# Output projection in the middle of the FFN iteration, its sum and statistics beside the seventh FFN bank

## The chip, the cores and the metric

The kernel runs on the eight cores of one Trainium2 chip. Each core holds one batch element of 8192 rows by 1024 and runs the same program; no core waits for another. The metric is the device time in microseconds of the slowest core. The engines are TensorE (PE; its weight loads are PEld), VectorE (DVE), ScalarE (ACT), GpSimd (POOL) and SyncE (SP), which here only issues DMAs. Each engine works through its own instruction list in order, and semaphores carry the dependences between them.

## The reference, cut to what matters

```
x = x + layernorm(attention(layernorm(x)))      # attention over the 16 heads of a row block, then @ Wo.T + bo
x = x + layernorm(ffn(layernorm(x)))
ffn(x): h = bitlinear(x, w1, b1); h = gelu(h); return bitlinear(h, w2, b2)
bitlinear(x, w, b):
    n = rmsnorm(x)                                # x * rsqrt(mean(x*x) + eps)
    s = 127 / max(|n|) ; q = round(n * s) / s     # one scale for a row
    wq = ternary weights with one scale for the matrix
    return q @ wq.T + b
```

The width is 1024, the hidden width of the FFN 4096. The scale of a row of the second bitlinear needs both the largest |h| of the row after gelu and the mean of its squares, over all 4096 columns.

## The kernel before, in words

A first stage computes the layernorm, the QKV projection and the attention of 64 tiles of 128 rows, prepares the ternary weights, and leaves the attention's output in DRAM (`oscr`). The second stage, which the change touches, runs over the same 64 tiles in a loop `for it in range(nt + 3)` that is written out once for each engine; the order of each engine's work is the order of the calls there. In one iteration four tiles are in flight:

- `b = it`: first FFN product. `pH` has three banks of 512 columns; for each of eight chunks `ch` PE runs 8 matmuls of 512 columns (L505) into bank n % 3. DVE takes the bank out with scale and bias into `hb` (`h_evac`, L833), ACT applies gelu in place (L666), DVE takes the largest |h| of the chunk (`g_max`, L838). PE may fill a bank only when the chunk three earlier has been taken out (semaphore `hE`). After the eighth gelu and two other steps, ACT squares all of `hb` and sums it (L679), and POOL makes `rg` out of the sum (L358, L360).
- `q = it - 1`: `g_quant` on DVE (L843 to L855) turns `hb` of the previous iteration into integers `gq`. Its second instruction (L846) waits for `rg`. `g_turn` (L862) transposes it, SP moves it by 16 DMAs into `gT`, and ACT centres it in four pieces (`center_g`, L610) after gelus 4 to 7.
- `c = it - 2`: second FFN product, 8 chunks of 8 matmuls (L519) into `pF`, each behind the chunk of L505 of the same number. `a = it - 3`: `f_evac` (L762 to L768) takes `pF` out with its statistics, `out_row` (L783 to L788) finishes the row tile.
- `y = it + 1`: `z_row` and `z_stats` (L794 to L803) form the first residual from `yb`; ACT's `abs_z` (L614) then overwrites `yb` with absolute values, `u_quant` (L807 to L823) makes `uq`, PE transposes it at the end of the iteration (`turn_u`, L452), and ACT puts it into `uT` (`evac_u`, L604), which the first matmul of the next iteration needs (semaphore `gXE`).
- `y + 1 = it + 2`: `proj_y` (L440), the output projection, 16 matmuls into `pY`, is the last thing that PE does in the iteration. Its result is taken out by `y_add` (L774 to L779: the sum with the bias into `yb` and its statistics) at the start of the next iteration, behind `f_evac` and ahead of `g_quant`.

So ACT's order at the end of an iteration is gelu 7, `center_g(3)`, `evac_u`, square; DVE's order across the border of two iterations is `h_evac(7)`, `g_max(6)`, `g_max(7)`, `f_evac`, `y_add`, `g_quant`, `h_evac(0)`, `g_turn`, `out_row`, `h_evac(1)`, `g_max(0)`, `z_row`, `z_stats`, `h_evac(2)`, and so on to `h_evac(5)`, `g_max(4)`, `u_quant`, `h_evac(6)`, `g_max(5)`, `h_evac(7)`. `y_add` waits for `yR` (the projection) and for `aZ` (`abs_z` of the tile before has read and rewritten `yb`); `proj_y` waits for its input tile (`oL`) and for `yE` (the `y_add` of the tile before has read `pY`).

Of the kernel before, what the change touches and what calls it, by code (L numbers as in the profile page):

```python
# [38 lines left out]
def build_program(nst=NST, mean_slot=MEAN_SLOT):  # L39
    s_len = 512 * nst  # L40
    nt = 4 * nst
# [27 lines left out]
    with ExitStack() as ctx:  # L69
# [108 lines left out]
        def fills_to(it):  # L178
            return min(max(it + 1, 0), nt)
# [182 lines left out]
        def tensor_prog(t):  # L362
# [71 lines left out]
            def proj_y(y):  # L434
                t.wait_ge(SM["oL%d" % (y % 3)], 16 * (y // 3 + 1))
                if y >= 1:
                    t.wait_ge(SM["yE"], y)
                for half in range(2):
                    for et in range(8):
                        ins = t.matmul(pY[:, 512 * half:512 * half + 512], ol[y % 3][:, et, :],  # L440
                                       wo[:, et, 512 * half:512 * half + 512],
                                       start=(et == 0), stop=(et == 7))
                ins.then_inc(SM["yR"], 1)

            def turn_u(y):
                t.wait_ge(SM["uR"], y + 1)
                if y == 0:
                    t.wait_ge(SM["ihL"], 16)
                if fill[0]:
                    t.wait_ge(SM["gXE"], fill[0])  # L450
                for k in range(8):
                    ins = t.transpose(pG[:, k, :], uq[:, 128 * k:128 * k + 128], idh[:])  # L452
                ins.then_inc(SM["gX"], 1)
                fill[0] += 1
# [38 lines left out]
            for it in range(nt + 3):  # L493
                y, b, c, q = it + 1, it, it - 2, it - 1
                for ch in range(8):
                    if 0 <= b < nt:
                        if ch == 0:
                            t.wait_ge(SM["gXE"], fills_to(it))
                            if b == 0:
                                t.wait_ge(SM["w1L"], 16)  # L500
                        n = 8 * b + ch
                        if n >= 3:
                            t.wait_ge(SM["hE"], n - 2)
                        for et in range(8):
                            ins = t.matmul(pH[:, n % 3, :], uT[b % 2][:, et, :],  # L505
                                           w1[:, et, 512 * ch:512 * ch + 512],
                                           start=(et == 0), stop=(et == 7))
                        ins.then_inc(SM["hR"], 1)
                    if 0 <= c < nt:
                        if ch == 0:  # L510
                            t.wait_ge(SM["gQ"], 4 * c + 4)
                            if c == 0:
                                t.wait_ge(SM["w2L"], 16)
                                t.wait_ge(SM["oE"], nt)
                            if c >= 1:
                                t.wait_ge(SM["fE"], c)
                        for kt in range(4 * ch, 4 * ch + 4):
                            for half in range(2):
                                ins = t.matmul(pF[:, 512 * half:512 * half + 512], gT[c % 2][:, :, kt],  # L519
                                               w2[:, kt, 512 * half:512 * half + 512],  # L520
                                               start=(kt == 0), stop=(kt == 31))
                        if ch == 7:
                            ins.then_inc(SM["fR"], 1)
                if it >= 2 and y < nt:
                    turn_u(y)
                if y + 1 < nt:
                    proj_y(y + 1)
                if it < 2:
                    turn_u(y)

# [150 lines left out]
        def vector_prog(v):  # L681
# [74 lines left out]
            def f_evac(a):  # L756
                v.wait_ge(SM["fR"], a + 1)
                if a == 0:
                    v.wait_ge(SM["b2L"], 16)
                if a >= 2:  # L760
                    v.wait_ge(SM["oSt%d" % (a % 2)], 16 * (a // 2))
                v.scalar_tensor_tensor(fb[a % 2][:], pF[:], k2[a % 6][:, 0:1], b2b[:],  # L762
                                       ALU.mult, ALU.add).then_inc(SM["fE"], 1)
                v.wait_ge(SM["fE"], a + 1)
                own.done(v.bn_stats(bnf[:, 0:6], fb[a % 2][:, 0:512]))
                own.done(v.bn_stats(bnf[:, 6:12], fb[a % 2][:, 512:1024]))
                own.wait()
                v.bn_aggr(mvf[a % 2][:], bnf[:]).then_inc(SM["dF"], 1)  # L768

            def y_add(y):  # L770
                v.wait_ge(SM["yR"], y + 1)
                if y >= 1:
                    v.wait_ge(SM["aZ"], y)
                v.tensor_tensor(yb[:], pY[:], bob[:], ALU.add).then_inc(SM["yE"], 1)  # L774
                v.wait_ge(SM["yE"], y + 1)
                own.done(v.bn_stats(bny[:, 0:6], yb[:, 0:512]))
                own.done(v.bn_stats(bny[:, 6:12], yb[:, 512:1024]))
                own.wait()
                v.bn_aggr(mvy[y % 2][:], bny[:]).then_inc(SM["dY"], 1)  # L779
# [25 lines left out]
            def u_quant(y):  # L805
                v.wait_ge(SM["aZ"], y + 1)
                own.done(v.tensor_reduce(amx[:], yb[:], AX, ALU.max))  # L807
                own.wait()
                v.wait_ge(SM["pRz"], y + 1)
                own.done(v.tensor_scalar(mcl[:], amx[:], ra[y % 2][:, 0:1], 1e-5, ALU.mult, ALU.max))  # L810
                own.wait()
                own.done(v.reciprocal(rcl[:], mcl[:]))
                own.done(v.tensor_scalar(k1[y % 2][:], mcl[:], wm127[:, 0:1], None, ALU.mult))
                own.wait()
                own.done(v.scalar_tensor_tensor(cca[:], ra[y % 2][:], 127.0, rcl[:], ALU.mult, ALU.mult))
                own.wait()
                own.done(v.scalar_tensor_tensor(ccb[:], mvz[y % 2][:, 0:1], -1.0, cca[:], ALU.mult, ALU.mult))
                own.wait()
                own.done(v.tensor_scalar(ccb[:], ccb[:], MAGIC, None, ALU.add))
                own.wait()  # L820
                if y >= 1:
                    v.wait_ge(SM["gX"], y)
                v.tensor_scalar(uq[:], zb[y % 5][:], cca[:, 0:1], ccb[:, 0:1],  # L823
                                ALU.mult, ALU.add).then_inc(SM["uR"], 1)
# [16 lines left out]
            def g_quant(b):  # L841
                own.wait()
                own.done(v.tensor_reduce(gmx[:], gm[:], AX, ALU.max))  # L843
                own.wait()
                v.wait_ge(SM["pRg"], b + 1)
                own.done(v.tensor_scalar(gcl[:], gmx[:], rg[b % 2][:, 0:1], 1e-5, ALU.mult, ALU.max))  # L846
                own.wait()
                own.done(v.reciprocal(grc[:], gcl[:]))
                own.done(v.tensor_scalar(k2[b % 6][:], gcl[:], wm127[:, 1:2], None, ALU.mult))
                own.wait()  # L850
                own.done(v.scalar_tensor_tensor(gca[:], rg[b % 2][:], 127.0, grc[:], ALU.mult, ALU.mult))  # L851
                own.wait()
                if b >= 1:
                    v.wait_ge(SM["gqT"], b)
                v.tensor_scalar(gq[:], hb[:], gca[:, 0:1], MAGIC, ALU.mult, ALU.add).then_inc(SM["gR"], 1)  # L855
# [56 lines left out]
            for it in range(nt + 3):  # L912
                a, b, y = it - 3, it, it + 1
                if 0 <= a < nt:
                    f_evac(a)
                if 2 <= y < nt:
                    y_add(y)
                if 0 <= it - 1 < nt:
                    g_quant(it - 1)
                if 0 <= b < nt:  # L920
                    h_evac(b, 0)
                if 0 <= it - 1 < nt:
                    g_turn(it - 1)
                if 0 <= a < nt:
                    out_row(a)
                if 0 <= b < nt:
                    h_evac(b, 1)
                    g_max(b, 0)
                if y < nt:
                    z_row(y)  # L930
                    z_stats(y)
                for c in range(2, 8):
                    if 0 <= b < nt:
                        h_evac(b, c)
                        g_max(b, c - 1)
                    if c == 5 and y < nt:
                        u_quant(y)
                if 0 <= b < nt:
                    g_max(b, 7)

# [41 lines left out]
```

## Time and profile before

| | us |
|---|---|
| device time, median of 3 runs | 3102.87 |
| lowest, highest | 3044.84, 3112.92 |
| the profiled execution's own time | 3043.79 |
| its span, slowest core | 3042.2 |
| spans of the eight cores | 3026.7 to 3042.2 |
| mean granted TensorE clock, eight cores | 0.984 to 0.988 |

| engine | busy us | share of the span |
|---|---|---|
| PE | 2830.7 | 93% |
| DVE | 2586.0 | 85% |
| ACT | 1639.1 | 54% |
| POOL | 514.8 | 17% |

The busy share is an average over both stages. The second stage begins near 897 us and fills the rest of the span; a stage with a loop is best read from the time that one iteration takes, and from the waits that stand in it.

### The profile page before, as it was taken

The numbers are of one execution on the slowest core, as the hardware profiler recorded it, in microseconds if no ns is written. First come the engines' busy times: TensorE is split into PE (matmuls) and PEld (weight loads), VectorE is DVE, ScalarE is ACT, GpSimd is POOL, SyncE is SP. The second block draws the span as 40 slices with busy tenths as digits, with TensorE's granted clock in tenths as the row PEclk, the third lists the DMA queues.
The fourth block names the chain that finished last, engine by engine and source line by source line (L and its number), as shares of the span: only waits on it lengthen the run. The fifth ranks groups of instructions, "written<-read, shape, count | busy, mean of one in ns | idle before, by whom it ended". The sixth has DMA issues, their size and how long they took to land.

```text
span 3042.2 us, 55373 instructions; the slowest of 8 cores (3026.7 to 3042.2 us)
## 1 busy us (share of the span) xinstructions
PE 2830.7 (93%) x18246; PEld 1500.1 (49%) x18434; DVE 2586.0 (85%) x4096; ACT 1639.1 (54%) x1942; POOL 514.8 (17%) x1088
## 2 busy tenths in 40 slices
PE   3999999999868999999999999999999999999996
PEld 1444444444434555555555555555555555555553
DVE  2688788888678999999999999999999899999984
ACT  2788798999764344344444444434434434434432
POOL 2111111111001111211211211211111111121110
PEclk9999999999979999999999999999999999999998
DMA  9798877777773222222222222222222222222212
GB/s 164 193 230 230 214 186 199 196 206 189 173 223 84 66 75 78 65 77 77 66 76 74 70 74 74 72 72 77 72 70 76 74 68 74 79 66 76 74 44 55
DMA packets 332380, 335.13 MB, mean 110 GB/s; under 512 B 231872, under 2 KB 246208, under 8 KB 329664
## 3 DMA queue, kind: packets, MB, share of 16 engines
q1 hardware_dynamic: 280720, 217.74, 27.0%
q10 hardware_dynamic: 27648, 75.51, 9.0%
q0 software_dynamic: 23728, 38.32, 5.9%
q8 instruction: 151, 2.47, 0.4%
q14 instruction: 133, 1.09, 0.1%
HBM read 197.21 MB, written 75.50 MB: 90 GB/s over the span
## 4 chain that ended last, share of the span: by engine, by line
DVE 47%; PE 27%; issue 16%; ACT 5%; DMA 2%; DVEq 2%; SPq 0%; POOL 0%; another core or an unknown queue 0%; ACTq 0%; POOLq 0%
PE pj L389 14%; DVE gsq L862 7%; PE pj L400 7%; DVE gm L838 5%; DVE hb L833 5%; DVE gq L855 5%; DVE sv L807 3%; DVE zb L795 2%; DVE fb L785 2%; DVE fb L762 2%; DVE yb L774 2%; PE pF L519 1%; DVE bnz L800 1%; ACT gT L610 1%; ACT hb L666 1%
## 5 line engine op out<-in xcount | busy, mean ns | idle before, releaser
L505 PE MATMUL pH<-w,uT 128*128 128x512 fp8e4 x4096 | 972.3, 381 | 73.7 <-DVE hb L833 64.5
L519 PE MATMUL pF<-w,gT 128*128 128x512 fp8e4 x4096 | 969.7, 380 | 12.4 <-ACT gT L610 10.4
L666 ACT ACTIVATE hb<-hb 128x512 f32<-128x512 f32 x512 | 320.1, 625 | 1159.2 <-DVE hb L833 1159.2
L519 PEld LDWEIGHTS pF<-w,gT 128*128 128x128 bf16 x4096 | 586.8, 143 | 337.6 <-issue 19.7
L505 PEld LDWEIGHTS pH<-w,uT 128*128 128x128 bf16 x4096 | 392.8, 98 | 570.4 <-issue 134.2
L389 PE MATMUL pj<-tT,wq 128*128 128x512 bf16 x1929 | 463.1, 384 | 26.8 <-issue 13.1
L833 DVE SCALAR_TENSOR_TENSOR hb<-pH,two,b1b 128x512 f32<-128x512 f32 x512 | 379.4, 741 | 21.9 <-PE pH L505 14.7
L838 DVE TENSOR_REDUCE gm<-hb 128x1 f32<-128x512 f32 x512 | 346.3, 676 | 35.0 <-ACT hb L666 34.7
L389 PEld LDWEIGHTS pj<-tT,wq 128*128 128x128 bf16 x2048 | 189.6, 99 | 226.2 <-issue 24.1
L610 ACT ACTIVATE gT<-gT,mmag 128x1024 bf16<-128x1024 f16 x256 | 290.3, 1134 | 17.0 <-DMA gT<-gsq 17.0
L400 PE MATMUL pj<-wq,tT 128*128 128x512 bf16 x1019 | 235.9, 384 | 11.9 <-DMA wq<-wqT 7.6
L862 DVE STREAM_TRANSPOSE gsq<-gq 128x2048 f32<-128x2048 f32 x64 | 238.2, 3722 | 0.4 <-DVE gq L855 0.4
L679 ACT ACTIVATE gsq<-hb 128x4096 bf16<-128x4096 f32 x64 | 230.8, 3606 | 0.0
L440 PE MATMUL pY<-wo,ol 128*128 128x512 bf16 x960 | 219.1, 381 | 3.9 <-DVE sc L725 0.3
L742 DVE STREAM_TRANSPOSE pT<-pn 32x512 bf16<-32x512 bf16 x256 | 179.9, 703 | 14.4 <-DVE pn L736 11.7
L358 POOL TENSOR_SCALAR pts<-two 128x1 f32<-128x1 f32 x64 | 12.3, 193 | 927.1 <-ACT gsq L679 927.1
L400 PEld LDWEIGHTS pj<-wq,tT 128*128 128x128 bf16 x1024 | 100.7, 99 | 136.8 <-issue 21.1
L855 DVE TENSOR_SCALAR gq<-hb,sv 128x4096 f16<-128x4096 f32 x64 | 150.6, 2353 | 11.6 <-DVE sv L851 11.5
L715 DVE TENSOR_TENSOR vn<-pj,bvb 128x512 bf16<-128x512 f32 x128 | 88.3, 691 | 81.1 <-PE pj L400 80.5
L440 PEld LDWEIGHTS pY<-wo,ol 128*128 128x128 bf16 x1024 | 97.9, 98 | 107.9 <-issue 2.6
L341 POOL TENSOR_TENSOR two<-pts,nhalf 128x1 f32<-128x1 f32 x64 | 138.7, 2167 | 9.8 <-POOL pts L339 0.4
L343 POOL TENSOR_SCALAR pts<-mvz 128x1 f32<-128x1 f32 x64 | 14.3, 223 | 705.9 <-DVE mvz L803 705.9
(97 smaller groups left out, 2899.7 us busy)
## 6 DMA issues: line engine op xcount, KB each, us to landing
gT<-gsq SPq DMA_DIRECT2D x1024, 64.0 KB, 2.0
wst<-w1T ACTq DMA_DIRECT2D x64, 512.0 KB, 6.6
wst<-w2T ACTq DMA_DIRECT2D x64, 512.0 KB, 6.6
xb<-x SPq DMA_DIRECT2D x64, 512.0 KB
out<-fb SPq DMA_DIRECT2D x64, 512.0 KB
xs<-x POOLq DMA_DIRECT2D x112, 256.0 KB, 7.0
vscr<-vn SPq DMA_DIRECT2D x128, 128.0 KB, 6.7
vh<-vscr SPq DMA_DIRECT2D x128, 128.0 KB, 7.1
```

What stands on the lines that cost most here:

```text
L389: ins = t.matmul(pj[:, n % 3, :], wq[:, et, 128 * k:128 * k + 128], tT[st % 2][:, et, :], start=(et == 0), stop=(et == 7))
L400: ins = t.matmul(pj[:, n % 3, :], tT[st % 2][:, et, 128 * i:128 * i + 128], wq[:, et, 2 * E + 512 * half:2 * E + 512 * half + 512], start= ...
L440: ins = t.matmul(pY[:, 512 * half:512 * half + 512], ol[y % 3][:, et, :], wo[:, et, 512 * half:512 * half + 512], start=(et == 0), stop=(e ...
L505: ins = t.matmul(pH[:, n % 3, :], uT[b % 2][:, et, :], w1[:, et, 512 * ch:512 * ch + 512], start=(et == 0), stop=(et == 7))
L519: ins = t.matmul(pF[:, 512 * half:512 * half + 512], gT[c % 2][:, :, kt], w2[:, kt, 512 * half:512 * half + 512], start=(kt == 0), stop=(k ...
L610: s.activation(part, part.bitcast(F16), ACT.Identity, bias=mmag[:, 0:1]).then_inc(SM["gQ"], 1)
L666: s.activation(hb[:, 512 * c:512 * c + 512], hb[:, 512 * c:512 * c + 512], ACT.Gelu).then_inc(SM["gE"], 1)
L679: s.activation(gsq[:], hb[:], ACT.Square, accum_out=ssg[b % 2][:]).then_inc(SM["sQ"], 1)
L833: v.scalar_tensor_tensor(hb[:, 512 * c:512 * c + 512], pH[:, n % 3, :], k1[b % 2][:, 0:1], b1b[:, 512 * c:512 * c + 512], ALU.mult, ALU.ad ...
L838: own.done(v.tensor_reduce(gm[:, c:c + 1], hb[:, 512 * c:512 * c + 512], AX, ALU.max, apply_absolute_value=True))
L855: v.tensor_scalar(gq[:], hb[:], gca[:, 0:1], MAGIC, ALU.mult, ALU.add).then_inc(SM["gR"], 1)
L862: v.transpose(gsq[:].bitcast(F32).rearrange("p (b t k) -> p k b t", b=4, t=32), gq[:].bitcast(F32).rearrange("p (k b i) -> p k b i", b=4, ...
```

## The change

In PE's program `proj_y(y + 1)` is called behind the second-product matmuls of chunk 3, in the middle of the iteration, and no longer at its end. In DVE's program `y_add` of the same tile, `y + 1 = it + 2`, is called in the chunk loop at `c == 6`, behind `h_evac(6)` and `g_max(5)` and ahead of `h_evac(7)`; the call at the start of the following iteration, between `f_evac` and `g_quant`, is gone. Tile numbers, buffers and semaphores are as they were.

```
--- before.py
+++ after.py
@@ -521,10 +521,10 @@
                                                start=(kt == 0), stop=(kt == 31))
                         if ch == 7:
                             ins.then_inc(SM["fR"], 1)
+                    if ch == 3 and y + 1 < nt:
+                        proj_y(y + 1)
                 if it >= 2 and y < nt:
                     turn_u(y)
-                if y + 1 < nt:
-                    proj_y(y + 1)
                 if it < 2:
                     turn_u(y)
 
@@ -913,8 +913,6 @@
                 a, b, y = it - 3, it, it + 1
                 if 0 <= a < nt:
                     f_evac(a)
-                if 2 <= y < nt:
-                    y_add(y)
                 if 0 <= it - 1 < nt:
                     g_quant(it - 1)
                 if 0 <= b < nt:
@@ -935,6 +933,8 @@
                         g_max(b, c - 1)
                     if c == 5 and y < nt:
                         u_quant(y)
+                    if c == 6 and y + 1 < nt:
+                        y_add(y + 1)
                 if 0 <= b < nt:
                     g_max(b, 7)
```

## Rows read from the trace of the kernel before

**Rows 1.** The page, part 4: the chain that ended last, by engine.

```profile
DVE 47%; PE 27%; issue 16%; ACT 5%; DMA 2%; DVEq 2%; SPq 0%; POOL 0%; another core or an unknown queue 0%; ACTq 0%; POOLq 0%
```

**Rows 2.** Windows: length, busy PE, PEld, DVE, ACT, POOL; clock, DMA share, GB/s.

```profile
1300.00:1400.00 100.00, 97.28 (x463) 52.97 (x465) 91.56 (x145) 45.48 (x52) 19.55 (x41) 1.00 0.27 74
...
950.40:955.60 5.20, 5.18 (x13) 1.93 (x14) 1.79 (x7) 3.37 (x2) 1.38 (x4) 0.50 0.14 44
...
2952.80:2955.90 3.10, 3.10 (x8) 1.11 (x7) 0.67 (x3) 2.67 (x2) 0.19 (x1) 0.50 0.00 0
```

**Rows 3.** Timeline of DVE: `f_evac` of iterations 3 and 62 (start, length).

```profile
981.39 1.28 DVE L762 SCALAR_TENSOR_TENSOR fb<-pF,k,b2b 128x1024 f32<-128x1024 f32 x1
...
2917.51 1.27 DVE L762 SCALAR_TENSOR_TENSOR fb<-pF,k,b2b 128x1024 f32<-128x1024 f32 x1
```

**Rows 4.** Timeline of PE, iterations 1 and 2: starts behind a pause.

```profile
919.86 5.34 PE L505 MATMUL pH<-w,uT 128*128 128x512 fp8e4 x24 [2.54 <-ACT uT L604]
928.68 3.43 PE L505 MATMUL pH<-w,uT 128*128 128x512 fp8e4 x8 [3.49 <-DVE hb L833]
...
950.42 3.57 PE L505 MATMUL pH<-w,uT 128*128 128x512 fp8e4 x8 [4.23 <-ACT uT L604]
953.78 2.86 PE L519 MATMUL pF<-w,gT 128*128 128x512 fp8e4 x8
956.48 1.89 PE L505 MATMUL pH<-w,uT 128*128 128x512 fp8e4 x8
```

**Rows 5.** Timeline of one steady iteration: start, length, engine; idle before it in brackets.

```profile
2001.82 1.22 DVE L774 TENSOR_TENSOR yb<-pY,bob 128x1024 f32<-128x1024 f32 x1
...
2004.19 0.55 POOL L360 TENSOR_TENSOR two<-pts,nhalf 128x1 f32<-128x1 f32 x1
...
2004.66 0.14 DVE L843 TENSOR_REDUCE sv<-gm 128x1 f32<-128x8 f32 x1
...
2004.97 0.21 DVE L846 TENSOR_SCALAR sv<-sv,two 128x1 f32<-128x1 f32 x1 [0.17 <-DVE sv L843]
...
2022.85 0.74 DVE L833 SCALAR_TENSOR_TENSOR hb<-pH,two,b1b 128x512 f32<-128x512 f32 x1
...
2027.78 0.74 DVE L833 SCALAR_TENSOR_TENSOR hb<-pH,two,b1b 128x512 f32<-128x512 f32 x1
...
2028.62 0.64 ACT L666 ACTIVATE hb<-hb 128x512 f32<-128x512 f32 x1 [2.64 <-DVE hb L833]
2029.04 0.74 DVE L833 SCALAR_TENSOR_TENSOR hb<-pH,two,b1b 128x512 f32<-128x512 f32 x1
...
2030.34 0.61 PE L452 MATMUL pG<-idh,uq 128*128 128x128 f16 x8
...
2034.24 1.03 PE L505 MATMUL pH<-w,uT 128*128 128x512 fp8e4 x4
```

**Rows 6.** Waits, 1000 to 2940 us: total us, times, longest.

```profile
PE pH L505 <- DVE hb L833: 57.0, 119, 0.9
DVE gm L838 <- ACT hb L666: 32.6, 59, 0.9
```

**Rows 7.** Timeline, border of iterations 62 and 63, where no projection is left.

```profile
2949.02 0.61 PE L452 MATMUL pG<-idh,uq 128*128 128x128 f16 x8
2949.22 0.61 ACT L666 ACTIVATE hb<-hb 128x512 f32<-128x512 f32 x1
...
2950.78 1.09 ACT L604 ACTIVATE uT<-pG,mmag 128x1024 bf16<-128x1024 f16 x1
2951.77 3.61 ACT L679 ACTIVATE gsq<-hb 128x4096 bf16<-128x4096 f32 x1
...
2952.12 3.21 PE L505 MATMUL pH<-w,uT 128*128 128x512 fp8e4 x8 [2.49 <-ACT uT L604]
...
2956.63 0.22 DVE L846 TENSOR_SCALAR sv<-sv,two 128x1 f32<-128x1 f32 x1 [3.06 <-POOL two L360]
...
2957.26 1.89 PE L505 MATMUL pH<-w,uT 128*128 128x512 fp8e4 x8
```

More of the change, by code:

```diff
@@ L523, in tensor_prog @@
                             ins.then_inc(SM["fR"], 1)
+                    if ch == 3 and y + 1 < nt:
+                        proj_y(y + 1)
                 if it >= 2 and y < nt:
                     turn_u(y)
-                if y + 1 < nt:
-                    proj_y(y + 1)
                 if it < 2:
@@ L915, in vector_prog @@
                     f_evac(a)
-                if 2 <= y < nt:
-                    y_add(y)
                 if 0 <= it - 1 < nt:
@@ L937, in vector_prog @@
                         u_quant(y)
+                    if c == 6 and y + 1 < nt:
+                        y_add(y + 1)
                 if 0 <= b < nt:
```

## The prediction

> **What bounds the kernel now.** I read the chain of waits first: DVE holds 47% of it and PE 27% [rows 1]. The chain's "issue" share of 16% has no single owner on the page. The change lies in the second stage, so I then cut a stretch of 100 us out of it: PE is busy for 97.28 us, DVE for 91.56, at a clock of 1.00 [rows 2]. That looks like PE's stage. The timeline of one iteration says otherwise. From `f_evac` of iteration 3 to that of iteration 62, 59 periods take 2917.51 - 981.39 = 1936.1 us, so one takes 32.82 us [rows 3]. PE's own work in a period is 128 matmuls of the FFN, and the transposes and the projection. Sixteen matmuls cost 5.34 - 1.89 = 3.45 us, 24 of them against 8 [rows 4], so 128 cost 27.6; transposes and projection together cost 2034.24 - 2030.34 = 3.90 [rows 5]. That is 31.5 us, and PE waits 57.0 us in 59 periods, 0.97 in each, for DVE to empty a bank [rows 6]. DVE, for its part, runs its list with one wait worth the name, 32.6 / 59 = 0.55 us for the last gelu [rows 6]; the rest of the 8% in which it is not busy are gaps of 0.1 to 0.2 us between dependent small instructions, such as the 0.17 ahead of L846 [rows 5]. So DVE's list, 32.82 - 0.55 = 32.27 us long, sets the period, and PE trails it by a little.
>
> **What y_add covers now.** L846 needs `rg`, which POOL finishes at 2004.19 + 0.55 = 2004.74; L843 starts at 2004.66 and L846 at 2004.97 [rows 5]. The result of the square arrives just as DVE comes to it. DVE came to it that late because `y_add` stood ahead: from its first instruction to L843 are 2004.66 - 2001.82 = 2.84 us [rows 5]. The trace holds the same place without a `y_add`: at the border of iterations 62 and 63 no tile is left to project, and there L846 sits idle for 3.06 us, released by POOL [rows 7]. This is the row on which the forecast rests.
>
> **The loop after the change, step by step.** Let T be the start of the last gelu of an iteration. ACT then runs gelu, `center_g(3)`, `evac_u`, square, and POOL its two steps; the time from T to L846 is 2956.63 - 2949.22 = 7.41 us [rows 7], none of which the change shortens, since all of it stands behind that gelu in ACT's order.
> - L846 to the start of `h_evac(5)`: 2022.85 - 2004.97 = 17.88 [rows 5]. Nothing in this part of DVE's list is moved. It would be at T + 25.3.
> - `h_evac(5)` to `h_evac(7)`: 2029.04 - 2022.85 = 6.19 [rows 5].
> - `y_add` now stands inside that stretch: + 2.84.
> - start of an `h_evac` to start of its gelu: 2028.62 - 2027.78 = 0.84 [rows 5].
>
> The next gelu 7 therefore starts at T + 7.41 + 17.88 + 6.19 + 2.84 + 0.84 = T + 35.16. Before, `y_add` lay beside the square; after, both are in one loop of dependences, one behind the other. DVE's 0.55 us wait for the last gelu may shrink, as `center_g(2)` will be over by then, but it is no longer a separate term: the loop goes through that gelu.
>
> **PE in the same loop.** The first matmul of an iteration needs `evac_u`: 2952.12 - 2949.22 = 2.90 us behind T [rows 7]. Before, the projection's 3.45 us ran in this time; now PE stands still, and the projection lies ahead of chunk 4 instead. Chunk 5 ends at T + 2.90 + 10 x 1.73 (chunks 0 to 4 of both products) + 3.45 + 1.89 = T + 25.5, against the T + 25.3 at which DVE wants it. So PE is late by 0.2 us, and the period is 35.4. The bank waits of chunks 4 and 5 vanish, 0.97 us of PE's time, which buys nothing: PE is ahead there.
>
> **The clock.** PE's list ends at T + 2.90 + 31.5 = T + 34.4 and starts again at T + 35.4 + 2.9 = T + 38.3: a pause of 3.9 us in each iteration (3.7 by the records, in which the last matmul's drain counts as work). The trace before has four pauses near that. Behind 2.54 us, 24 matmuls took the usual 5.34: no loss. Behind 3.49, 8 took 3.43 against 1.89: 1.54 lost before the work ran out. Behind 4.23, two chunks took 956.48 - 950.42 = 6.06 against 3.45: 2.61 lost [rows 4]. Behind 2.49, 2957.26 - 2952.12 = 5.14 against 3.45: 1.69 lost [rows 7]. In the last two the granted clock is 0.50 for 3 to 5 us, which is 1.2 GHz and not 2.4 [rows 2]. The range for an iteration is 0 to 2.6; I take the mean of the four, 1.46, say 1.5, since the new pause lies between the last two in length. Early in the iteration PE has no slack towards chunk 5, so what the clock takes there goes into the period in full.
>
> The Trainium skill, "TensorE: Matmul & The Clock Gate", section "What's actually happening", holds that for modelling the ramp costs under 1% of a typical kernel's span; by that sentence the whole clock term would be below 30 us here and the time below 3234 us.
>
> **What costs nothing, and what covers it.** `y_add`'s wait for the projection: that one ends near T + 20.3, DVE asks at about T + 31. `proj_y`'s wait for `yE`: the `y_add` before it now ends ahead of T. The DMAs of `oscr` are asked for two iterations ahead and SP's list is not touched, nor POOL's: `ry` is still made behind `f_evac` in POOL's order, as before, and `z_row` asks for it over 10 us after L846. `f_evac` starts earlier relative to L846 and frees `pF` near T + 2.7, ahead of the second product's T + 4.6. The buffers `yb` and `mvy` are read by `u_quant` and `z_row` of the same iteration ahead of the new place. If `z_row` were to wait for `ry`, each microsecond would add to the loop, but the cover is 10 us.
>
> **The sum.** Sixty-two `y_add`s move. Each period grows by 35.4 - 32.82 = 2.6 us: 62 x 2.6 = 160. The first two borders have no `f_evac` and waited for the square even with `y_add` ahead of it; there the loop grows by 2.84 each, within the rounding. The clock: 60 x 1.5 = 90 (the first two borders have their pauses already [rows 4]). The profiled execution took 3043.8 us, so 3043.8 + 250 = 3294, about 8% more; I write 3300. The median shown, 3102.87, lies 59 above that execution, and the upper end of the range has room for part of such a difference.
>
> **Rivals.**
> 1. *The clock holds.* The first pause of 2.54 us cost nothing [rows 4]. Then the period is 35.4 and the time 3043.8 + 160 = 3204; if PE were also not late, 62 x (35.16 - 32.82) = 145, giving 3189. Against: three of the four pauses cost 1.5 us or more, and the two longest did. Chance 0.15.
> 2. *The clock stays low for longer.* At 2.6 us a border: 3043.8 + 160 + 156 = 3360, and more with a second slow stretch. Chance 0.10.
> 3. *Not slower.* With `y_add` gone from the front, `h_evac(1)` and `h_evac(2)` come 2.84 us earlier, PE's 0.97 us of bank waits vanishes, and the gelu wait of 0.55 too. If nothing took the place of the cover, the period would fall to DVE's own 32.27: 62 x 0.55 = 34 us less, 3010. It decides from the point at which the square's result is there before DVE asks, 3 us earlier than in the trace. For it: the whole of `y_add` has a place where PE has slack. Against: the 3.06 us idle row [rows 7], and no step of ACT gets ahead. Even then DVE's list keeps the gain near 1%; only PE's own 31.5 us as the period, 80 us less, would be over 2%. Chance 0.03.
> 4. *Half the price.* Some of the 3 us gap is refilled, for instance because ACT, free of `center_g(2)` at that time, reaches the square sooner relative to DVE. Half of the first term and no clock term: 3124. Chance 0.04.
>
> **How the numbers follow.** The forecast, loop through the square with the clock falling at most borders, has 0.68: 3240 to 3350 around 3300. The rivals hold the rest. The range of 3190 to 3380 takes in rival 1 and the cheaper part of rival 2 and leaves out rivals 3 and 4 and a long low clock. A measurement of this kernel tells about 2% from no change: slower by over 2% is 0.95 (the forecast, rivals 1, 2 and most of 4), within 0.04, faster 0.01.
>
> **What would show it.** Right: L846 idle for 2.6 to 3.1 us behind POOL in each iteration; the first L505 of each iteration idle behind ACT L604 for 3.5 to 4 us; PE's bank waits on L833 near nothing in the middle of the iteration; an `f_evac` to `f_evac` distance of 35.4 us plus what the clock takes; stretches at 0.50 in the PEclk line of the second stage, and small waits of L833 on PE's chunk 5. Wrong: a period near 35.2 with a clock of 1.00 (rival 1), L846 without idle time (rival 3), or a wait that is not in this list, such as `y_add` on the projection or `z_row` on POOL.

## The result, and the profile after

The changed kernel takes 3304.75 us (median of 6 runs, 3300.14 to 3433.96) against 3075.22 for the kernel before (6 runs, 3038.88 to 3112.92). The ratio is 1.086, with a 95% interval of 1.084 to 1.087: the kernel is 8.6% slower. Some executions of these kernels are longer on the cores of one die, at a lower clock on that die; the ratios in this document leave them out. The profiled executions, to which all rows belong, took 3304.45 and 3043.79 us: 261 us more.

The page of the changed kernel, busy times (part 1) and the chain that ended last (part 4):

```profile
PE 2909.7 (88%) x18246; PEld 1523.9 (46%) x18434; DVE 2584.5 (78%) x4096; ACT 1650.9 (50%) x1942; POOL 535.9 (16%) x1088
...
PE 65%; DVE 16%; issue 9%; ACT 5%; DMA 3%; SPq 1%; DVEq 1%; another core or an unknown queue 0%; ACTq 0%; POOL 0%; POOLq 0%
```

DVE does the same work in the same time (2584.5 us busy, 2586.0 before). PE is busy for 79 us more (2830.7 before) with the same number of matmuls, so they ran slower for part of the time. The chain has turned over: before it was DVE's by 47% [rows 1], now it is PE's by 65%.

The waits of the changed kernel from 1000 to 3100 us (total, times, longest):

```profile
PE pH L505 <- ACT uT L604: 216.3, 56, 4.2
DVE sv L846 <- POOL two L360: 174.6, 57, 3.4
DVE hb L833 <- PE pH L505: 103.1, 61, 2.4
...
DVE gm L838 <- ACT hb L666: 12.9, 56, 0.2
```

The wait of PE for DVE's banks, the first row of [rows 6], is gone from this list. In its place are three new ones: PE waits 216.3 / 56 = 3.86 us at each border for `evac_u`, L846 waits 174.6 / 57 = 3.06 us for the square's result, and `h_evac` waits for PE, 1.8 us in each iteration.

PE's timeline over two borders, and over a third one later (start, length, idle before it):

```profile
2108.09 1.89 PE L505 MATMUL pH<-w,uT 128*128 128x512 fp8e4 x8 [3.81 <-ACT uT L604]
...
2111.54 1.89 PE L505 MATMUL pH<-w,uT 128*128 128x512 fp8e4 x8
...
2122.11 3.40 PE L440 MATMUL pY<-wo,ol 128*128 128x512 bf16 x15
2125.35 1.89 PE L505 MATMUL pH<-w,uT 128*128 128x512 fp8e4 x8
...
2139.16 0.61 PE L452 MATMUL pG<-idh,uq 128*128 128x128 f16 x8
2143.59 3.42 PE L505 MATMUL pH<-w,uT 128*128 128x512 fp8e4 x8 [3.81 <-ACT uT L604]
...
2148.72 1.89 PE L505 MATMUL pH<-w,uT 128*128 128x512 fp8e4 x8
...
2180.77 3.07 PE L505 MATMUL pH<-w,uT 128*128 128x512 fp8e4 x8 [3.81 <-ACT uT L604]
...
2292.32 3.57 PE L505 MATMUL pH<-w,uT 128*128 128x512 fp8e4 x8 [3.81 <-ACT uT L604]
...
2298.25 1.89 PE L505 MATMUL pH<-w,uT 128*128 128x512 fp8e4 x8
...
2330.30 2.42 PE L505 MATMUL pH<-w,uT 128*128 128x512 fp8e4 x8 [3.81 <-ACT uT L604]
```

The three iterations begin behind the same pause of 3.81 us. Behind the first the clock held: the next chunk starts 3.45 us later, and the iteration takes 2143.59 - 2108.09 = 35.50 us. Behind the second it did not: 2148.72 - 2143.59 = 5.13 us to the next chunk, 1.68 lost, and the iteration takes 2180.77 - 2143.59 = 37.18 us. Behind the third the clock was down for longer: 2298.25 - 2292.32 = 5.93 us to the next chunk, 2.48 lost, and the iteration takes 2330.30 - 2292.32 = 37.98 us. The whole of the loss is in the period each time. The windows show the clock itself, 1.00, 0.61 and 0.50 over the three starts (length, busy PE, PEld, DVE, ACT, POOL; clock, DMA share, GB/s):

```profile
2108.00:2112.00 4.00, 3.91 (x19) 2.18 (x20) 1.43 (x4) 3.44 (x2) 0.26 (x2) 1.00 0.09 23
2143.60:2148.00 4.40, 4.40 (x13) 1.88 (x14) 1.33 (x4) 3.33 (x2) 0.76 (x3) 0.61 0.15 47
...
2292.30:2297.30 5.00, 4.98 (x12) 1.83 (x13) 1.74 (x6) 3.37 (x2) 1.18 (x4) 0.50 0.05 14
```

From the first `f_evac` (iteration 3) to that of iteration 62, DVE's timeline goes from 994.55 to 3179.64 us: 59 periods of 37.04 us, against 32.82 [rows 3]. That is 249 of the 261 us. Of the 59 periods nine are 35.5 to 35.9 us long, so the clock held at their start; 45 are 37.0 to 37.5 us, and five are 38.0 us, as behind the third pause.

### The profile page after: what moved, and what is told of

It reads as the page before. It is cut to its first block, busy times and chain, and to the rows that moved or that the text cites. A ratio compares the mean times of both kernels' runs of the same rounds, so it can differ in the third digit from the quotient of the medians.

```text
span 3302.9 us, 55373 instructions; the slowest of 8 cores (3276.6 to 3302.9 us)
## 1 busy us (share of the span) xinstructions
PE 2909.7 (88%) x18246; PEld 1523.9 (46%) x18434; DVE 2584.5 (78%) x4096; ACT 1650.9 (50%) x1942; POOL 535.9 (16%) x1088
## 4 chain that ended last, share of the span: by engine, by line
PE 65%; DVE 16%; issue 9%; ACT 5%; DMA 3%; SPq 1%; DVEq 1%; another core or an unknown queue 0%; ACTq 0%; POOL 0%; POOLq 0%
PE pH L505 21%; PE pF L519 17%; PE pj L389 12%; PE pY L440 6%; PE pj L400 6%; DVE hb L833 3%; DVE gm L838 3%; DVE sv L807 2%; DVE yb L774 2%; ACT uT L604 2%; DVE bny L776 1%; DVE bny L777 1%; PE pS L416 1%; PE pO L428 1%; PE pX L368 1%
## 5 line engine op out<-in xcount | busy, mean ns | idle before, releaser
L505 PE MATMUL pH<-w,uT 128*128 128x512 fp8e4 x4096 | 1024.2, 396 | 251.7 <-ACT uT L604 246.8
L519 PE MATMUL pF<-w,gT 128*128 128x512 fp8e4 x4096 | 1007.4, 391 | 10.6 <-ACT gT L610 8.6
L505 PEld LDWEIGHTS pH<-w,uT 128*128 128x128 bf16 x4096 | 406.2, 100 | 740.4 <-issue 311.2
L833 DVE SCALAR_TENSOR_TENSOR hb<-pH,two,b1b 128x512 f32<-128x512 f32 x512 | 379.8, 742 | 129.6 <-PE pH L505 115.7
L846 DVE TENSOR_SCALAR sv<-sv,two 128x1 f32<-128x1 f32 x64 | 13.7, 215 | 199.2 <-POOL two L360 199.2
L341 POOL TENSOR_TENSOR two<-pts,nhalf 128x1 f32<-128x1 f32 x64 | 161.2, 2519 | 9.8 <-POOL pts L339 0.4
```

The source lines that it names most:

```text
L505: ins = t.matmul(pH[:, n % 3, :], uT[b % 2][:, et, :], w1[:, et, 512 * ch:512 * ch + 512], start=(et == 0), stop=(et == 7))
L833: v.scalar_tensor_tensor(hb[:, 512 * c:512 * c + 512], pH[:, n % 3, :], k1[b % 2][:, 0:1], b1b[:, 512 * c:512 * c + 512], ALU.mult, ALU.ad ...
```

## The experiments

Two things were open. First, which of the change's two parts costs, and whether it is the wait for the square or PE's late chunk 5 that closes the loop: by the prediction's own working they are 0.2 us apart, without the clock. Second, whether PE's slow start is due to its clock and is what makes the difference of 1.5 us. The rival to the first was that the 3.06 us of L846 are the cost by themselves, the rival to the second that PE restarts slowly for another reason, or that the fall of the clock costs wherever it happens.

### e1: PE's part alone

```
+                    if ch == 3 and y + 1 < nt:
+                        proj_y(y + 1)
                 if it >= 2 and y < nt:
                     turn_u(y)
-                if y + 1 < nt:
-                    proj_y(y + 1)
```

`y_add` stays behind `f_evac`.

> The projection goes to chunk 3, y_add stays at the start of the next iteration, where it lies beside the square. Theory (the cost comes from y_add inside the loop through gelu 7; the projection's place costs only a little): PE has 31.1 us from its first matmul to the transposes, and from the start of the transposes through evac_u to the next first matmul about 2.1 us, so a period of 33.2 us against 32.82; pauses of about 1.4 us, clock 1.00, L846 without idle time: 3044 + 62 x 0.4 = 3068 us, at most 1.5% above the kernel before. Rival (taking the projection away from the border is what costs, by the pause and the clock): pauses of 3.8 us and a fallen clock also here, 3200 us or more.

Measured: 3083 us, ratio 1.013 (1.011 to 1.015). The waits from 1030 to 2900 us:

```profile
PE pH L505 <- ACT uT L604: 96.0, 56, 1.7
DVE hb L833 <- PE pH L505: 48.6, 99, 0.7
...
DVE sv L846 <- POOL two L360: 10.2, 52, 0.5
```

The period is 33.40 us (`f_evac` at 2026.51 and 2059.91), 0.2 more than expected, because the pause is 1.7 and not 1.4 us. In the 1800 us from 1100 on the granted clock is 1.00: this pause did not bring it down. PE's new place for the projection costs 1.3%, and L846 has its cover. The rival, 3200 us or more, is out.

### e2: DVE's part alone

`y_add` goes to `c == 6`, and the projection stays last in PE's iteration, one tile further ahead so that its result is there. Iteration 0 runs an extra one, `proj_y(2)`, behind chunk 3. Against the kernel before, with the places between the parts left out (`...`):

```
-                if y + 1 < nt:
-                    proj_y(y + 1)
+                if y + 2 < nt:
+                    proj_y(y + 2)
...
-                if 2 <= y < nt:
-                    y_add(y)
...
+                    if c == 6 and y + 1 < nt:
+                        y_add(y + 1)
```

> y_add goes beside the seventh bank, the projection stays last in PE's iteration (one tile further ahead). Theory: the loop through gelu 7, square and y_add is closed, 35.16 us, 3044 + 62 x 2.34 = 3189 us. PE still pauses for about 3.6 us at the border and its clock still falls, but without the projection ahead of chunk 5 that chunk ends near T + 22.1 + up to 2.6 against T + 25.3, so the clock's loss is hidden: h_evac(5) hardly waits for PE, L846 idles for 3.06 us. Rival (the clock's fall costs wherever it happens): 3280 to 3300 us as in the changed kernel.

Measured: 3197 us, ratio 1.050 (1.048 to 1.053). DVE's timeline, two successive iterations:

```profile
2017.85 1.27 DVE L764 SCALAR_TENSOR_TENSOR fb<-pF,k,b2b 128x1024 f32<-128x1024 f32 x1
...
2023.95 0.21 DVE L848 TENSOR_SCALAR sv<-sv,two 128x1 f32<-128x1 f32 x1 [3.06 <-POOL two L360]
...
2052.91 1.28 DVE L764 SCALAR_TENSOR_TENSOR fb<-pF,k,b2b 128x1024 f32<-128x1024 f32 x1
```

(L764 and L848 are L762 and L846 of the other kernels.) The period is 35.06 us, 35.16 by the sum. The time came out 8 us above the 3189 of the theory. The first iterations account for that: from the stage's first L505 to the first `f_evac` core 2 takes 104.5 us, against 84.8 in the kernel before, and in iteration 0 PE stands for 10.24 us for the input of the extra projection. One step of the theory did not hold. PE's waits in the same stretch (1030 to 2900 us):

```profile
PE pH L505 <- DVE hb L835: 99.4, 106, 1.6
PE pH L505 <- ACT uT L606: 68.7, 54, 1.6
```

One iteration of PE's timeline:

```profile
2034.66 1.89 PE L505 MATMUL pH<-w,uT 128*128 128x512 fp8e4 x8 [1.24 <-DVE hb L835]
...
2038.86 1.89 PE L505 MATMUL pH<-w,uT 128*128 128x512 fp8e4 x8 [0.58 <-DVE hb L835]
...
2054.50 1.89 PE L505 MATMUL pH<-w,uT 128*128 128x512 fp8e4 x8 [1.22 <-ACT uT L606]
```

I expected a pause of 3.6 us at the border and a falling clock whose loss is hidden. The pause is 1.2 us, since the projection still runs while `evac_u` is awaited, and the clock is 1.00 from 1100 to 2900 us. PE's idle time of about 3 us in an iteration is spread over the banks of chunks 4 and 5 and the border, and nothing falls. So this run does not tell whether the clock's loss would have been hidden.

### e3: the changed kernel with PE kept busy at the border

```
                 if it >= 2 and y < nt:
                     turn_u(y)
+                if it >= 2 and y + 1 < nt:
+                    t.wait_ge(SM["yE"], it + 3)
+                    for i in range(14):
+                        t.matmul(pY[:, 0:512], wo[:, 0, 0:128], wo[:, 0, 0:512], start=True, stop=True)
```

> The changed kernel, with 14 extra matmuls of 512 columns (3.0 us) into the free pY behind the transposes; they compute nothing that is used, and end before the next first matmul is due. Theory (the border pause takes the clock down, and what that costs goes into the period): pauses under 1 us, clock 1.00 in the whole stage, the period at 35.5 us in each iteration (the length that the changed kernel shows in the iterations in which its clock stays up), 3303 - 60 x 1.54 = about 3210 us. Rival (chunk 5 is late for a reason other than the clock, such as the restart behind a wait): 3300 us as before the filler.

Measured: 3219 us, ratio 1.057 (1.054 to 1.061), some 85 us less than the changed kernel, with 840 matmuls more. The windows from 1100 to 2900 us, of the changed kernel and of this one:

```profile
1100.00:2900.00 1800.00, 1607.84 (x7329) 859.12 (x7375) 1448.76 (x2277) 714.74 (x775) 316.32 (x630) 0.96 0.24 64
```

```profile
1100.00:2900.00 1800.00, 1751.49 (x8299) 948.62 (x8399) 1510.37 (x2376) 739.68 (x807) 330.25 (x656) 1.00 0.25 67
```

The starts behind the remaining pause, and the period of 35.50 us between them:

```profile
2063.70 1.89 PE L505 MATMUL pH<-w,uT 128*128 128x512 fp8e4 x8 [0.80 <-ACT uT L608]
...
2099.21 1.89 PE L505 MATMUL pH<-w,uT 128*128 128x512 fp8e4 x8 [0.80 <-ACT uT L608]
```

The clock is 1.00, the chunks take their 1.89 us, and the iterations have the length of the changed kernel's fast ones. The term for the clock is shown: about 85 us, by what PE does in the pause and nothing else. Two waits of DVE from 1030 to 2900 us tell which loop is left (L850 and L837 are L846 and L833 of the other kernels):

```profile
DVE sv L850 <- POOL two L360: 162.9, 53, 3.4
...
DVE hb L837 <- PE pH L505: 15.5, 43, 0.7
```

The square's wait is still 3.07 us, and DVE waits for PE 15.5 / 43 = 0.36 us: without the clock's loss the loop through PE is the longer one by about as much.

The Trainium skill, "TensorE: Matmul & The Clock Gate", section "HAM oscillation — how this bites in real kernels", describes a loop whose waits between bursts take the clock down again and again. The two windows agree with it: 0.96 with a pause of 3.8 us in each iteration, 1.00 with 0.8. Its sentence under "What's actually happening", that the ramp is under 1% of a typical span, does not fit here: 85 us are 2.6% of 3305.

### e4: the changed kernel with a short square

The square runs over 512 of the 4096 columns (seven eighths of the sum of squares are left out).

```
-                    s.activation(gsq[:], hb[:], ACT.Square, accum_out=ssg[b % 2][:]).then_inc(SM["sQ"], 1)
+                    s.activation(gsq[:, 0:512], hb[:, 0:512], ACT.Square, accum_out=ssg[b % 2][:]).then_inc(SM["sQ"], 1)
```

> The changed kernel with the square over 512 of 4096 columns (seven eighths of the sum of squares are left out): 3.05 us less on ACT between gelu 7 and L846. Theory (two loops of nearly equal length are closed, and the one through PE is the longer: evac_u, chunks 0 to 4, the projection, chunk 5, h_evac(5), u_quant, y_add, gelu 7): L846's idle time goes from 3.06 us to near 0, but h_evac(4) and h_evac(5) wait for PE by as much more, and the time stays at 3300 us, at most 10 us less. Rival (the square's wait of 3 us sets the time by itself, as the row of idle time suggests): 62 x 3.06 = 190 us less, 3113 us.

Measured: 3299 us, ratio 1.083 (1.080 to 1.086), against 3305 for the changed kernel. DVE's timeline in one iteration, and its wait for PE from 1030 to 2900 us:

```profile
2068.49 0.21 DVE L846 TENSOR_SCALAR sv<-sv,two 128x1 f32<-128x1 f32 x1 [0.18 <-DVE sv L843]
...
2087.81 0.75 DVE L833 SCALAR_TENSOR_TENSOR hb<-pH,two,b1b 128x512 f32<-128x512 f32 x1 [2.77 <-PE pH L505]
...
2091.26 0.75 DVE L833 SCALAR_TENSOR_TENSOR hb<-pH,two,b1b 128x512 f32<-128x512 f32 x1 [2.11 <-PE pH L505]
```

```profile
DVE hb L833 <- PE pH L505: 231.1, 100, 3.6
```

The 3.06 us of idle time ahead of L846 are gone, and next to nothing is gained: they have moved to `h_evac(4)` and `h_evac(5)`, where DVE now waits 4.9 us for PE (1.8 before the edit). In the changed kernel the square's wait is the longest of DVE's and not the one that sets the time. That is the loop through PE: `evac_u`, chunks 0 to 4, the projection, chunk 5, `h_evac(5)`, `u_quant`, `y_add`, the last gelu.

### e5: the kernel of e2 with the same short square

> The kernel of e2 (y_add beside the seventh bank, projection last) with the square over 512 of 4096 columns (seven eighths of the sum of squares are left out). Theory: here the loop through the square is the only long one (e2: 35.1 us), since PE has no projection ahead of chunk 5; without 3.05 us of the square the period falls to DVE's own list, 32.3 us: 3197 - 62 x 2.9 = 3017 us. The same edit brought nothing in e4, where the loop through PE stands beside it. Rival (the square is not on the path, and its idle time only moves to another wait, as in e4): 3190 us or more.

Measured: 3022 us, ratio 0.993 (0.992 to 0.994), 175 us less than e2. The period is 32.17 us, and L846 (here L848) is no longer in the list of waits. The same edit that brought 5 us in e4 brings 175 here, where no projection stands ahead of chunk 5. So the change closes both loops. The one through the square costs 5% alone (e2), the one through PE 8.3% alone (e4, of which nearly 3% is the clock's by e3), together they cost 8.6%: the longer one is paid, and not their sum.

### e6: the projection behind chunk 5

```
-                    if ch == 3 and y + 1 < nt:
+                    if ch == 5 and y + 1 < nt:
                         proj_y(y + 1)
```

> The changed kernel with the projection behind chunk 5 and not behind chunk 3. Theory: the clock's loss, up to 1.4 us of it, goes into the time in which PE waits for the banks of h_evac(1) and h_evac(2), as in e2, but the projection's 3.45 us now stand ahead of chunk 6: by e2's rows chunk 5 starts 14.9 us behind L846, chunk 6 then ends 23.8 us behind it, and h_evac(6) wants it at 22.8. Period 36.2 us, pause at the border 2.5 us, clock 1.00 or nearly: 3044 + 62 x 3.4 = 3255 us. Rival (only the projection ahead of chunk 5 matters; past it the loop through the square of 35.16 us is left): 3195 us, as e2.

Measured: 3251 us in the profiled execution; the other three took 3376 to 3517 us and are left out. So there is no interval, and this run carries less than the others, though in two of those three runs four of the cores took the same 3238 to 3251 us. Its waits from 1030 to 2900 us:

```profile
PE pH L505 <- ACT uT L604: 120.0, 51, 2.7
PE pH L505 <- DVE hb L833: 61.1, 80, 1.6
DVE hb L833 <- PE pH L505: 50.5, 51, 1.4
```

The period is 36.16 us (`f_evac` at 2002.03 and 2038.19), as worked out: `h_evac(6)` now waits 1.0 us for chunk 6. Behind pauses of 2.3 to 2.7 us at the border the clock fell at nearly half of the borders (0.98 from 1100 to 2900 us), and here its loss does not show: the iteration from 2003.61 with the clock up and the one from 2039.77, whose first chunk took 3.41 us, are both 36.16 us long. What is lost ahead of the bank waits of chunks 4 and 5 (1.23 and 0.59 us in the one, none over 0.3 in the other) is taken out of them. These are the starts behind the pause, PE's timeline:

```profile
2003.61 1.89 PE L505 MATMUL pH<-w,uT 128*128 128x512 fp8e4 x8 [2.34 <-ACT uT L604]
...
2039.77 3.41 PE L505 MATMUL pH<-w,uT 128*128 128x512 fp8e4 x8 [2.33 <-ACT uT L604]
...
2075.93 1.89 PE L505 MATMUL pH<-w,uT 128*128 128x512 fp8e4 x8 [2.33 <-ACT uT L604]
```

The rival that the place of the projection no longer matters behind chunk 5 is out.

### e7: the cover put back

The kernel of e2, with other DVE work in the place that `y_add` left. `z_row` and `z_stats` were behind `g_max(0)`:

```
                 if 0 <= a < nt:
                     f_evac(a)
+                if y < nt:
+                    z_row(y)
+                    z_stats(y)
...
-                    if c == 5 and y < nt:
+                    if c == 4 and y < nt:
                         u_quant(y)
```

On POOL `ry` of the tile y + 1 is made ahead of `rg` of the same iteration, and ACT's `abs_z` follows the gelu of chunk 1.

> The kernel of e2, with z_row and z_stats (2.96 us of DVE) put where y_add stood, POOL's ry made one iteration ahead so that they can run there, abs_z behind the second gelu, and u_quant behind g_max(3), so that DVE has work while chunk 5 is still running. Theory: the time of the square is covered again, the loop through y_add and the square is as long as DVE's list, and that list loses its wait of 0.55 us for the last gelu: period 32.25 us, 3044 - 62 x 0.57 = 3009 us, 1.1% below the kernel before. Rival (a late y_add costs by itself, because it holds back h_evac(7) and the last gelu): no better than e2, 3190 us; a second one (z_row that early makes h_evac(3) to h_evac(5) wait for PE's banks): 33.5 us, 3085 us.

Measured: 3027 us, ratio 0.995 (0.993 to 0.996). The square's result meets DVE as it did before the change:

```profile
2003.64 0.55 POOL L365 TENSOR_TENSOR two<-pts,nhalf 128x1 f32<-128x1 f32 x1
...
2004.00 0.21 DVE L810 BATCH_NORM_AGGREGATE mvz<-bnz 128x2 f32<-128x12 f32 x1
...
2004.44 0.21 DVE L853 TENSOR_SCALAR sv<-sv,two 128x1 f32<-128x1 f32 x1 [0.17 <-DVE sv L850]
```

The period is 32.26 us (`f_evac` at 2030.64 and 2062.91), 32.25 expected. The time fell by 17 us and not by 35. The greater part of what is missing lies in the first iterations: from the stage's first L505 to the first `f_evac` core 2 takes 983.92 - 887.34 = 96.6 us, against 981.39 - 896.63 = 84.8 in the kernel before. In iteration 0 PE stands for 9.68 us for the input of the extra projection, and L853 (L846 of the other kernels) for 10.15 us behind it. And over all 59 periods the mean is 32.35 us, 0.1 above the expected one. With `y_add` where the change put it and both covers in place, the kernel is no slower than before: a late `y_add` by itself costs nothing.

### e8: the last step of out_row on ACT

The kernel of e7; `cf` and its negative are made between `g_quant` and `g_turn`, and ACT does the last addition ahead of the gelu of chunk 1.

```
-                v.tensor_scalar(fb[a % 2][:], fb[a % 2][:], cf[:, 0:1], None,
-                                ALU.subtract).then_inc(SM["oR"], 1)
...
+                s.activation(fb[a % 2][:], fb[a % 2][:], ACT.Identity, bias=ncf[a % 2][:, 0:1]).then_inc(SM["oR"], 1)
```

> The kernel of e7, with the last step of out_row (0.75 us of DVE in each iteration) given to ACT, the small operands made ahead of g_turn. Theory (DVE's list is the period, in e7 as in the kernel before): 0.6 to 0.65 us less in each of 64 iterations, period 31.6 to 31.9 us, where PE's own 31.5 us is nearly reached: 2970 to 2985 us. Rival (PE or the loop through evac_u bounds e7 already): no gain over e7, or 10 us at most.

Measured: 2996 us, ratio 0.984 (0.983 to 0.986). The chain that ended last:

```profile
PE 89%; DVE 3%; DMA 2%; issue 2%; ACT 2%; SPq 0%; another core or an unknown queue 0%; ACTq 0%; DVEq 0%; POOL 0%; POOLq 0%
```

The period is 31.7 us (`f_evac` at 2039.99, 2071.72 and 2103.41), within the expectation; the total is 11 us above it. From the stage's first L505 to the first `f_evac` core 2 takes 989.08 - 890.27 = 98.8 us, as long a start as in e7 or longer. The chain is now PE's by 89%, and its 31.5 us of work in an iteration are nearly all of the period. This is the fastest of the kernels tried, 1.6% below the kernel before.

## Why the prediction was right

**The time.** 3300 forecast, 3304.75 measured; 250 us of growth over the profiled execution by the sum, 261 measured.

**The period without the clock.** 35.4 us forecast, 35.50 measured in the iterations in which the clock held. The small difference lies in the handing over from chunk 5 to `h_evac(5)`, which the sum took at nothing.

**The clock.** 1.5 us a border forecast as the mean over four pauses, 37.04 - 35.50 = 1.54 measured. That the mean came out so well is luck. It stood for a mixture of pauses of different lengths, of which one cost nothing; in the changed kernel the pauses are nearly all alike, 3.8 to 4.2 us, and what they cost is not: nothing at nine of 59 borders, 1.7 us at 45, and 2.5 us at five, near the 2.61 of [rows 4]. e3 shows that the term is the clock's.

**Which wait sets the time.** Here the prediction put its weight in the wrong place. It called the idle 3.06 us of L846 [rows 7] the row on which it rests. The row was read correctly, 3.06 us came back in each iteration, and by e2 it is worth 5% where PE leaves room. But e4 shows that in the changed kernel it could be taken away for 5 us. The paragraph on PE had the second loop and found it longer by 0.2 us (about 0.35 by e3), and put the clock's loss on top of it; with that loss it is 2 us longer than the first. The sum was right because it went by the longer of the two.

**What costs nothing.** `y_add` on the projection, `proj_y` on `yE`, the DMAs and POOL's order: none of these waits is in the list of the changed kernel. PE's waits for banks did vanish and bought nothing, as written.

**The first borders.** Two steps failed here: "there the loop grows by 2.84 each, within the rounding", and that these borders "have their pauses already" and so cost no more by the clock. The first L505 of the stage, in the kernel before and in the changed one, and the changed one's first `f_evac`, all on core 2:

```profile
896.63 11.01 PE L505 MATMUL pH<-w,uT 128*128 128x512 fp8e4 x40
```

```profile
890.31 9.59 PE L505 MATMUL pH<-w,uT 128*128 128x512 fp8e4 x32
...
988.16 1.27 DVE L762 SCALAR_TENSOR_TENSOR fb<-pF,k,b2b 128x1024 f32<-128x1024 f32 x1
```

From the one to the other are 97.85 us, against 981.39 - 896.63 = 84.76 before: 13.1 us more, where three borders at 2.6 to 2.84 would give 8. On core 4 it is 96.44 against 84.59. (The dates themselves differ more from core to core, since the stage of the changed kernel begins at 877 us on one core and at 898 on another.) L846 waits 4.70 and 5.74 us there on core 2, against 2.08 and 3.12 before, 2.6 us more each time. The pauses of PE grew from 2.54 to 5.85 and from 4.23 to 6.48 us. Behind the first the 24 matmuls took 7.34 us and no longer 5.34; behind the second the clock's loss was there before, but then DVE waited only 1.70 us for PE and now waits 2.85 and 2.11. That this makes up the other 5 us is an inference; no run takes it apart.

**The rivals.** That the clock holds (rival 1) is what e3 builds by force: 3219 us where 3204 was worked out. Rival 3, no slower kernel, needed the square's result 3 us earlier; e5 grants that to e2 and comes out at 3022 us, 0.7% below the kernel before, close to the 3010 of its sum. In the changed kernel itself the same grant would not have been enough, which its condition missed: the loop through PE had to be opened as well. Rival 2, the clock low for longer, happened at the five borders of 59 that cost 2.5 us, and not as the rule. Rival 4 did not happen.

## What to carry to other kernels

When work is moved out of a place where it ran beside another engine's long step, look for what takes over there on every engine: here one edit uncovered two waits at the same border, the square for DVE and `evac_u` for PE, and each closed a loop of dependences through the work's new place. Add up each loop around one whole iteration and take the longest; the longest wait of an engine may belong to the shorter one, and shortening it then gives nothing. A pause of PE in a loop has a second price in its clock, which is paid in the period only if nothing between the pause and the next handover has slack; a few matmuls of no use took it away (e3), and with the same idle time in three pieces it did not arise (e2).

## What the runs showed of the hardware

The granted clock does not follow from the length of the last pause alone. Behind the same 3.81 us it stayed at full speed (2.4 GHz) at one border and dropped to half (1.2 GHz) at the next; in e6, behind 2.33 us, it fell at one border and held at the next; in e1 it held behind 1.7 us, and in e2, where PE stands still for 3 us of each 35 in three pieces of 1.2, 0.6 and 1.2 us, it was 1.00 from 1100 to 2900 us. I had expected it to fall there too. When it fell in the changed kernel, the loss was 1.7 us at 45 borders and 2.5 us at five.
